# Two-layer attention and FFN kernel: the order of the layer-1 setup and of the routing weights

**Profiler page.** One profiled execution on the slowest core, in us unless ns is written; L12 is line 12 of the kernel. 1 busy time (PEld: TensorE's weight loads), 2 busy tenths in 40 slices (PEclk: granted clock), 3 DMA queues, 4 the chain that ended last, 5 costly groups with the idle time before them and its releaser, 6 DMA issues.

```text
span 1128.3 us, 27570 instructions
## 1 busy us (share of the span) xinstructions
PE 859.1 (76%) x11828; PEld 553.6 (49%) x11848; DVE 705.0 (62%) x1299; ACT 578.5 (51%) x920; POOL 397.9 (35%) x247
## 2 busy tenths in 40 slices
PE   4988996679777897649977889757977778652966
PEld 2566774245346675316434677423633667420433
DVE  6557777556646778565843777766572478763651
ACT  2225774552354776453354487554345478542354
POOL 6103752033510754012811365203370077400720
PEclk8898997689998999669988799877998989675998
DMA  7901110098022211049204111008802221007400
GB/s 268 278 4 40 41 60 2 0 261 290 2 59 67 68 48 33 1 155 310 87 6 111 43 56 41 21 1 257 282 5 58 67 69 59 21 1 239 135 4 10
DMA packets 51641, 100.47 MB, mean 89 GB/s; under 512 B 5960, under 2 KB 39896, under 8 KB 47656
## 3 DMA queue, kind: packets, MB, share of 16 engines
q1 hardware_dynamic: 51520, 98.72, 29.2%
HBM read 68.85 MB, written 29.85 MB: 87 GB/s over the span
## 4 chain that ended last, share of the span: by engine, by line
PE 49%; DVE 22%; ACT 12%; DMA 6%; issue 6%; POOL 4%; SPq 1%; DVEq 0%; ACTq 0%; POOLq 0%
PE PS L675 6%; PE PS L655 5%; PE PS L660 5%; DVE R L1545 5%; POOL RG L541 3%; PE PS L912 3%; PE PS L742 3%; ACT RG L1282 3%; PE PS L863 3%; PE PS L845 3%; PE PS L830 2%; PE PS L777 2%; PE PS L735 2%; PE PS L835 2%; DMA QR<-d_e 2%
## 5 line engine op out<-in xcount | busy, mean ns | idle before, releaser
L541 POOL TENSOR_TENSOR RG<-RG,MB 128x1024 f32<-128x1024 f32 x84 | 199.1, 2402 | 146.7 <-DMA MB<-d_m 146.7
L1545 DVE TRANSPOSE_TENSOR_REDUCE R<-RG 128x32 f32<-128x1024 f32 x128 | 158.1, 1240 | 82.3 <-ACT RG L1179 79.9
L1179 ACT ACTIVATE RG<-PS 128x512 f32<-128x512 f32 x256 | 145.8, 600 | 100.7 <-PE PS L742 78.0
L1136 ACT ACTIVATE RG<-RG 128x1024 f32<-128x1024 f32 x128 | 135.5, 1062 | 30.2 <-POOL RG L541 19.7
L1708 DVE TENSOR_REDUCE M<-PS 128x1 f32<-128x512 f32 (+3 forms) x176 | 104.7, 637 | 58.0 <-PE PS L865 57.5
L1282 ACT ACTIVATE RG<-PS 128x384 f32<-128x384 f32 (+1 forms) x192 | 89.8, 543 | 55.5 <-PE PS L898 55.0
L777 PE MATMUL PS<-RG,VP 128*32 128x64 f32 x4096 | 92.9, 240 | 30.1 <-ACT RG L1136 29.4
L735 PE MATMUL PS<-QBD,KS 128*128 128x64 bf16 x2048 | 101.2, 198 | 12.8 <-DMA QR<-d_e 11.1
L742 PE MATMUL PS<-QR,ET 128*128 128x32 bf16 x2560 | 105.2, 194 | 0.5 <-issue 0.5
L735 PEld LDWEIGHTS PS<-QBD,KS 128*128 128x128 bf16 x2048 | 87.0, 102 | 35.9 <-issue 27.2
L777 PEld LDWEIGHTS PS<-RG,VP 128*32 128x32 f32 x4096 | 72.1, 122 | 61.1 <-ACT RG L1136 37.6
(11 more groups left out here) (257 smaller groups left out, 1539.7 us busy)
## 6 DMA issues: line engine op xcount, KB each, us to landing
MB<-d_m SPq DMA_DIRECT2D x28, 512.0 KB, 3.8
MB<-d_w SPq DMA_DIRECT2D x16, 512.0 KB, 4.4
RG<-d_w SPq DMA_DIRECT2D x16, 512.0 KB, 12.5
d_c<-RG SPq DMA_DIRECT2D x28, 256.0 KB, 4.7
KS<-d_k SPq DMA_DIRECT2D x16, 384.0 KB, 5.8
QR<-d_e SPq DMA_DIRECT2D x8, 768.0 KB, 8.3
KS<-d_c SPq DMA_DIRECT2D x8, 768.0 KB, 8.5
QR<-d_c SPq DMA_DIRECT2D x8, 768.0 KB, 9.2
```

Of the source, the lines that this page charges most:

```text
L541: nc.gpsimd.tensor_tensor(tile, tile, MB[:, u % 2, :], ALU.subtract).then_inc(sub_pool, 1)
L1136: A(tile, tile, ACT.Exp, scale=1.0 / sqrt(HD)).then_inc(p_ready, 1)
L1179: A(tile[:, :, g * NQ:(g + 1) * NQ], bank(B_S + n % NSB).rearrange("p (h q) -> p h q", h=H), ACT.Copy).then_inc(sc_copied, 1)
L1545: V.tensor_reduce(R1[:, kb, :], tile.rearrange("p (a c) -> p a c", c=32), AX.X, ALU.max, apply_transpose=True).then_inc(red_done, 1)
```

**Old kernel.**

- time, median of 3 runs: 1134.81 us (1134.55 to 1135.58)
- profiled execution, its time / its span: 1131.02 us / 1128.3 us
- TensorE matmul busy: 859.1 us (76%)
- VectorE busy: 705.0 us (62%)
- ScalarE busy: 578.5 us (51%)
- GpSimd busy: 397.9 us (35%)
- TensorE clock granted, mean: 0.882 of full speed
- chain that ended last, by engine: PE 49%, DVE 22%, ACT 12%, DMA 6%, issue 6%
- spread into `MB`, 512 KB, issue to landing: 4.4 us (median of 16)
- spread into `RG`, 512 KB, issue to landing: 12.5 us (median of 16)

**Reference program.**

```python
# layer 1, attention: amplitude and phase of queries and keys
q_amp = softplus(x @ Wq_amp.T);  q_phi = pi * tanh(x @ Wq_phi.T)       # keys alike
q_amp = q_amp / sqrt(mean(q_amp * q_amp, axis=-1) + eps)
q_cos, q_sin = q_amp * cos(q_phi), q_amp * sin(q_phi)
scores = (q_cos @ k_cos + q_sin @ k_sin) / sqrt(HEAD_DIM) * exp(score_log_scale)
# layer 1, FFN: top 2 of 8 experts, and a shared FFN
scores = softmax(xt @ gate_w.T);  top_vals, idx = top_k(scores, 2)
xs = xt[:, None, :] * weights[:, :, None]
for e in range(8):
    h = silu(xs @ w1[e].T + b1[e]);  x2 = h @ w2[e].T + b2[e];  x3 = xs @ w3[e].T + b3[e]
    y = y + sum(x2 * x3 * (idx == e))
z = silu(xt @ sw1.T) * (xt @ sw2.T) @ sw3.T
```

**Change tried.** In the setup of layer 1 ScalarE takes the logarithms of softplus ahead of the two sine operations, and the second step of the shared FFN (`shared1(1)`, a SiLU) comes between them. VectorE finds the second expert, and builds the weights, after the parts of the cosines and sines; with another batch to come, this falls after the first subtraction of that batch's setup. TensorE turns the weights after step 11 of the next batch's FFN, and in the last batch after the shared FFN. The queue of DMAs takes up the weights and all four first spreads after the loads of the stacked parts. GpSimd splits the next batch's keys ahead of its first two products with spreads.

```diff
--- before.py
+++ after.py
@@ -121,6 +121,7 @@
 NM_AT = (24, 44)
 HEAD_AT = {(33, 35, 37, 38, 41, 43)[n] if n < 6 else 38 + n: n for n in range(16)}
 NSLOT1 = 54
+AT_WEIGHTS = 3
 SPLIT_BEFORE = (0, 2, 3, 5)
 EXPERT_AT = {e: (a, a + 1, a + 4, a + 4) for e, a in enumerate(range(0, 32, 4))}
 AT_STATS, AT_NORM, AT_TURN, AT_TURNED, AT_LOGITS, AT_ROUTE = 44, 47, 49, 50, 51, 52
@@ -425,10 +426,6 @@
                 sp.wait_ge(sub_dve, due(sub_dve, b))
                 sp.wait_ge(sub_pool, due(sub_pool, b))
 
-                sp.wait_ge(wt_r, due(wt_r, b))
-                sp.dma_start(d_w.rearrange("e a s -> (e a) s"), WT[:, :]).then_inc(dw_out, 16)
-                sp.wait_ge(dw_out, due(dw_out, b))
-
                 def spread(e):
                     if e >= 4:
                         sp.wait_ge(xs_r, due(xs_r, b, e - 3))
@@ -438,8 +435,6 @@
                     sp.dma_start(spread_of(e).rearrange("p a s -> p (a s)"),
                                  d_w[e:e + 1].rearrange("e a s -> e (a s)").to_broadcast([P, 2 * S])).then_inc(wb_in[e % 4], 16)
 
-                spread(0)
-                spread(1)
                 sp.wait_ge(parts1, due(parts1, b, 1))
                 for first, n, part in K_RUNS:
                     for c in range(first, first + n):
@@ -456,7 +451,10 @@
                     if half_ == 0:
                         sp.wait_ge(dc_q, due(dc_q, b))
                     sp.dma_start(QL[0:ROWS, hs, :], d_c[0, :, :, :, hs, :].rearrange("c u d h s -> (c u d) h s")).then_inc(l1_in[half_], 16)
-                for e in range(2, 4):
+                sp.wait_ge(wt_r, due(wt_r, b))
+                sp.dma_start(d_w.rearrange("e a s -> (e a) s"), WT[:, :]).then_inc(dw_out, 16)
+                sp.wait_ge(dw_out, due(dw_out, b))
+                for e in range(4):
                     spread(e)
                 if not last:
                     setup_out(b + 1)
@@ -567,11 +565,11 @@
                     pool.wait_ge(c3_r, due(c3_r, b, e + 1))
                     nc.gpsimd.tensor_tensor(C3[e % 2], C3[e % 2], spread_of(e)[:, 1, :], ALU.mult).then_inc(c3m_r, 1)
 
-                weighted(0)
-                weighted(1)
                 if not last:
                     for piece in range(2):
                         split_keys(b + 1, piece)
+                weighted(0)
+                weighted(1)
                 for e in range(E):
                     if e + 2 < E:
                         weighted(e + 2)
@@ -628,7 +626,7 @@
 
                 if c:
                     pe.wait_ge(amp_r, due(amp_r, c - 1))
-                    pe.wait_ge(wt_r, due(wt_r, c - 1))
+                    pe.wait_ge(lg_read1, due(lg_read1, c - 1))
                 mm(bank(B_MISC), w("WqT"), XT0[:, :], start=True, stop=True).then_inc(proj_q, 1)
                 mm(bank(B_PV), w("WkT"), XT0[:, :], start=True, stop=True).then_inc(proj_k, 1)
 
@@ -812,6 +810,12 @@
                     pe.wait_ge(h1_r, due(h1_r, b, s))
                 mm(bank(B_H), w("tsw1", s * P, P), XT[:, :], start=True, stop=True)
                 mm(bank(B_U), w("tsw2", s * P, P), XT[:, :], start=True, stop=True).then_inc(hu1_ps, 1)
+
+            def weights_turned(b):
+                pe.wait_ge(wm_r, due(wm_r, b))
+                for t in range(T):
+                    last = nc.tensor.transpose(PS[0:2 * E, B_PV, t * P:(t + 1) * P], WMK[:, t, :], w("ident"))
+                last.then_inc(wt_ps, 1)
 
             def ffn1_shared_out(b):
                 pe.wait_ge(h1_r, due(h1_r, b))
@@ -1024,15 +1028,17 @@
                     pe.wait_ge(tp_sb, due(tp_sb, b, n + 1))
                     pe.wait_ge(sq_r, due(sq_r, b, n + 1))
                     mm(bank(B_S + n), w("mean8"), SQ[:, t, :], start=True, stop=True).then_inc(msq_ps, 1)
-                pe.wait_ge(wm_r, due(wm_r, b))
-                for t in range(T):
-                    last = nc.tensor.transpose(PS[0:2 * E, B_PV, t * P:(t + 1) * P], WMK[:, t, :], w("ident"))
-                last.then_inc(wt_ps, 1)
                 ffn1_shared_out(b)
                 if more:
                     project(b + 1)
                     for s in range(TAIL_STEPS, FFN_STEPS):
                         ffn_one(b + 1, s)
+                        if s == TAIL_STEPS + AT_WEIGHTS:
+                            pe.wait_ge(qk_sb, due(qk_sb, b + 1))
+                            weights_turned(b)
+                else:
+                    weights_turned(b)
+                if more:
                     ffn_out(b + 1, E)
                     pe.wait_ge(hh_ready, due(hh_ready, b + 1))
                 pe.wait_ge(lnsq_r, due(lnsq_r, b))
@@ -1202,8 +1208,6 @@
                 for n, t in enumerate(ORDER1):
                     act.wait_ge(abz_r, due(abz_r, b, n + 1))
                     A(EX[:, t, :], NAB[:, t, :], ACT.Exp, scale=-1.0).then_inc(ex_r, 1)
-                act.wait_ge(tp_sb, due(tp_sb, b))
-                A(ATP, TP, ACT.Abs).then_inc(abs_r, 1)
                 act.wait_ge(lge_r, due(lge_r, b))
                 A(EQ[:, :, :], KEY[:, :, :], ACT.Exp).then_inc(lgx_r, 1)
 
@@ -1232,17 +1236,22 @@
                         act.wait_ge(y_c, due(y_c, b, e - 1))
                     A(C3[e % 2], bank(B_U), ACT.Identity, bias=w("b3", e, 1)).then_inc(c3_r, 1)
 
+                def square(n):
+                    act.wait_ge(amp_r, due(amp_r, b, n + 1))
+                    A(SQ[:, ORDER1[n], :], EX[:, ORDER1[n], :], ACT.Square).then_inc(sq_r, 1)
+
                 shared1(0)
-                act.wait_ge(abs_r, due(abs_r, b))
-                A(SI, TP, ACT.Sin, scale=pi).then_inc(cos_r, 1)
-                A(CO, ATP, ACT.Sin, scale=-pi, bias=w("halfpi")).then_inc(cos_r, 1)
                 for n, t in enumerate(ORDER1):
                     act.wait_ge(u_r, due(u_r, b, n + 1))
                     A(LNU[:, t, :], U1[:, t, :], ACT.Ln).then_inc(ln_r, 1)
-                for n, t in enumerate(ORDER1):
-                    act.wait_ge(amp_r, due(amp_r, b, n + 1))
-                    A(SQ[:, t, :], EX[:, t, :], ACT.Square).then_inc(sq_r, 1)
-
+                act.wait_ge(tp_sb, due(tp_sb, b))
+                A(ATP, TP, ACT.Abs).then_inc(abs_r, 1)
+                square(0)
+                shared1(1)
+                A(SI, TP, ACT.Sin, scale=pi).then_inc(cos_r, 1)
+                square(1)
+                act.wait_ge(abs_r, due(abs_r, b))
+                A(CO, ATP, ACT.Sin, scale=-pi, bias=w("halfpi")).then_inc(cos_r, 1)
                 for n, t in enumerate(ORDER1):
                     act.wait_ge(msq_ps, due(msq_ps, b, n + 1))
                     A(RT[:, t, :], bank(B_S + n), ACT.Ln, bias=epsc).then_inc(lnsq_r, 1)
@@ -1255,7 +1264,6 @@
                 for n, t in enumerate(ORDER1):
                     act.wait_ge(rest1_r, due(rest1_r, b, n + 1))
                     A(PARTS1[:, t, 1, :, :], R4[:, t, :, :], ACT.Copy).then_inc(mid1_r, 1)
-                shared1(1)
                 if more:
                     for s in range(TAIL_STEPS, FFN_STEPS):
                         if s - TAIL_STEPS in SPLIT_BEFORE:
@@ -1656,23 +1664,17 @@
                     link(V.tensor_tensor(C1[:, t, :], LNU[:, t, :], C1[:, t, :], ALU.subtract))
                     V.scalar_tensor_tensor(out=EX[:, t, :], in0=bank(AMP_BANK[t]), scalar=0.0, in1=C1[:, t, :],
                                            op0=ALU.max, op1=ALU.add).then_inc(amp_r, 1)
-                without(LG[:, :, :], OH1[:, :, :])
-                first_max(LG[:, :, :], m2[:, :], OH2[:, :, :])
-                wmk = WMK[:, :, :].rearrange("p t (e a) -> p t a e", a=2)
-                link(V.tensor_tensor(wmk[:, :, 1, :], OH1[:, :, :], OH2[:, :, :], ALU.add))
-                V.tensor_tensor(wmk[:, :, 0, :], WM[:, :, :], wmk[:, :, 1, :], ALU.mult).then_inc(wm_r, 1)
                 dve.wait_ge(cos_r, due(cos_r, b))
                 dve.wait_ge(amp_r, due(amp_r, b))
                 for n, t in enumerate(ORDER1):
                     V.tensor_tensor(CS4[:, t, 0, :], EX[:, t, :], CO[:, t, :], ALU.mult)
                     last = V.tensor_tensor(CS4[:, t, 1, :], EX[:, t, :], SI[:, t, :], ALU.mult)
                 link(last)
+                shared_hh(1)
                 for n, t in enumerate(ORDER1):
                     dve.wait_ge(rt_r, due(rt_r, b, n + 1))
                     V.tensor_tensor(CS4[:, t, :, :], CS4[:, t, :, :], RT[:, t, None, :].to_broadcast([P, 2, S]), ALU.mult
                                     ).then_inc(cs_r, 1)
-                dve.wait_ge(wt_ps, due(wt_ps, b))
-                V.tensor_copy(WT[:, :], PS[0:2 * E, B_PV, :]).then_inc(wt_r, 1)
                 for n, t in enumerate(ORDER1):
                     dve.wait_ge(hi1_r, due(hi1_r, b, n + 1))
                     dve.wait_ge(cs_r, due(cs_r, b, n + 1))
@@ -1681,15 +1683,33 @@
                     dve.wait_ge(mid1_r, due(mid1_r, b, n + 1))
                     dve.wait_ge(rest1_r, due(rest1_r, b, n + 1))
```

(20 more changed lines are left out.)

**After the run.** The kernel now needs 2.4% more time.

| | before | after |
|---|---|---|
| time, median | 1135.19 us (1134.55 to 1138.22, 4 runs) | 1163.68 us (1157.70 to 1164.89, 4 runs) |
| profiled execution, its time / its span | 1131.02 / 1128.3 us | 1164.38 / 1161.9 us |

The changed kernel is slower: ratio 1.0239, 95% interval 1.0205 to 1.0272, or 28.5 us by the medians. The profiled executions differ by 33.4 us, as the one before was quicker than its median.

A forecast was written before the change was run, and what follows sets the result against it. It took TensorE's idle 10.91 us as the gain and the full DMA queues (share 1.03) as the limit: three batches -3 us, last batch +9 us, sum +6 us, so 1141 us, range 1131 to 1148.

The forecast's parts named there:

- The last batch: Layer 1 setup without an FFN to hide behind: write lands near 1046, expert 0 starts about 1052, not 1042.52; 8 to 9 us lost.
- 1 us given back at expert 2: Last batch: the old order lost some of the delay at expert 2 anyway, so 8 to 9 us remain.
- the setup's and the loads': Setup of layer 1: parts finish 0.7 us later; in the last batch the write, queued behind 768 KB loads, lands near 1046.
- The first three batches: Layer 1 setup handing over to the next batch's FFN: 1 us gained per batch, 3 us in all.
- a gap of about 2.5 us in the queue: DMA queues, first three batches: the weights' round trip, now in the middle of the transfers, opens this gap.
- the time at which expert 4's spread is needed: GpSimd, first batch: spread moves from about 277 to 282, wanted at 279; its use before was taken as 281.97.
- the clock: TensorE, next batch's FFN: third step near 4 us sooner, minus about 1 us for weight transposes; no slower clock was counted.

**Why the prediction had the direction right and the size wrong.**

The forecast was 1141 us, 6 us slower; the kernel took 1163.68 us, 28.5 us slower by the medians, far outside the range of 1131 to 1148.

**The main cause.** The routing weights' write, 32 KB, and the first two of their spreads, 512 KB each, stood behind four 768 KB loads in the one DMA queue, and the queue's issuer waited for the write before it issued anything else. With that order alone put into the new setup (and GpSimd's new order), and all the arithmetic of the weights left early, the kernel took 1165.04 us (1.0261 of before, interval 1.0234 to 1.0288): the whole loss. With the write early again and only the spreads behind the loads it took 1144.91 us; with the spreads early as well, and GpSimd in its old order, 1132.54 us. So by the medians the write's place costs 20.1 us and the spreads' 12.4 us, and by the profiled executions 14.7 and 17.2 us: both cost, and which costs more is not settled. The write held the issuer for 6.5, 8.1, 7.6 and 11.15 us in the four batches; in the kernel before it landed in 1.6 us. Each time it landed 0.2 us behind the last of the loads, and the queue ran dry around that time: in the first batch the engines' share was 0.46 in the 5 us around it, and 1.03 before. The Trainium skill, "DMA: Bandwidth & Descriptors", section "Queues, rings and completion order", says that each DMA engine takes descriptors in ring order and that a completion lands only behind every earlier write of that engine; the trace agrees, as the write in the last batch took seven times its usual 1.6 us behind 768 KB loads.

What this does to the first three batches shows in the time at which GpSimd starts the product with expert 4's spread, in us from the start of each batch's setup:

| kernel | time | batch 0 | batch 1 | batch 2 |
|---|---|---|---|---|
| before (no wait) | 1135.19 | 78.6 | 77.7 | 77.8 |
| new setup alone | 1132.54 | 75.9 | 74.3 | 74.9 |
| with the first spreads late | 1144.91 | 78.7 | 77.5 | 75.7 |
| with the write late, too | 1165.04 | 81.5 | 80.5 | 79.9 |
| changed kernel | 1163.68 | 80.1 | 81.7 | 80.5 |

In all but the first row GpSimd waited for that spread.

**The last batch: right mechanism, size 13.5 us and not 8 to 9.** The prediction had the write queue behind the loads and delay expert 0 from 1042.52 to about 1052, with 1 us given back at expert 2. Measured from the first product of the setup, expert 0 came 13.3 us later (61.0 against 47.7 us), and expert 2 was still 13.4 us later (71.9 against 58.5): nothing was given back. The terms that were too small are the setup's and the loads'. The prediction had the write land at 1046, which is 51.2 us after the first product of the setup. That is earlier than the last load had landed before (52.8 us), though the write was to stand behind it. In the changed kernel the loads landed at 55.1 us, and the first spread was issued at 55.3, about 4 us later than forecast. The loads were late because the parts were: they went out 2.9 us later than before (31.4 against 28.5 us), where the prediction had 0.7. One more table load ahead of them, 1.28 us, and about 1.5 us of slower first products make most of that. The Trainium skill, "ScalarE activation tables: per-element evaluation and per-set limits", section "What a function is on this engine", has 1283 ns between functions of different sets and no switch within one; the trace agrees: 1.28 us each, and none between the SiLU and the sine behind it. The new setup alone lengthened the last stage by 3.5 us, and the weights' late place alone by 10.2 us; together they make the 13.5 but for 0.2 us. With the weights at their old place in the last batch alone the kernel took 1148.45 us, and the last stage fell from 136.9 to 127.4 us.

**The first three batches: forecast 1 us gained each, measured 2.5, 3.9 and 6.6 us lost.** Here even the sign was wrong, so the direction of the whole came out right through the last batch. That the issuer's wait would open a gap of about 2.5 us in the queue was right. Two other steps failed.

First, the time at which expert 4's spread is needed, and how late it comes. The prediction took GpSimd's product at 281.97 us of the kernel before for the one with that spread; it was expert 5's. Expert 4's was at 278.30, 3.7 us sooner, and its spread had landed at 275.7, so that it had 2.6 us to spare and not 5. The prediction had the spread come 5 us later. Counted from the start of each setup, it landed 4.0, 8.4 and 9.4 us later (80.0, 81.6 and 80.4 us against 76.0, 73.2 and 71.0). GpSimd waited 3.82, 5.16 and 4.14 us for it, and its product with expert 7's spread, the last of the row, was 2.7, 6.5 and 3.9 us later than before. An early FFN makes the experts start sooner, and so turns each microsecond of a late spread into a wait.

This is why the parts do not add: the setup alone gives 2.8 us, the weights' late place alone costs 14.5 us (1149.83), both together 28.5 us. In the last batch they do add, as said. In the first three stages together the setup alone gave 10.4 us and the weights' late place alone cost 3.1 us, but both cost 13.0 us. With the old setup, whose FFN comes later, GpSimd waited at most 1.4 us for expert 4's spread, and the write held the issuer for only 2.4 to 3.3 us.

Second, the clock, which the prediction put at nothing. It had the third step of the next batch's FFN start near 4 us sooner, and all but 1 us of that reach the first score product. The step did start 5.9, 3.5 and 3.7 us sooner (37.6, 39.2 and 39.0 us after the start of the setup). But in the first batch it began after 3.76 us without work, and its pairs of products took 2.08, 1.71, 1.71 and 1.24 us: 6.7 us where four at 0.86 take 3.4. The granted clock was 0.57 from 238 to 243 and 0.74 in the next 5 us; that is half speed, 1.2 of 2.4 GHz, for most of it. The gain at the first score product shrank to 2.4, 1.2 and 1.4 us (65.5 to 65.8 us after the setup's start; 67.0 to 67.8 before). When the weights' work was taken back out of this stretch, the first score came at 62.8 to 63.2 us, but the kernel was no faster, since expert 4's spread was then waited for.

**The setup's order was sound.** Alone it took 1132.54 us against 1135.34 us (0.9973, interval 0.9951 to 0.9994). The first score product comes 4 to 5 us sooner in each of three batches, of which the stages keep 1.4, 6.0 and 3.0 us, and the last batch loses 3.5 us, having no FFN.

**What stays open.** The profiled stretches outside layer 1 differ by up to 7.4 us between the kernels (570.2 to 577.6 us over seven profiles), and do not follow the changes; no run isolated them. Why the loss grows from the first to the third batch (2.5, 3.9, 6.6 us) was not separated either, nor how much of it is waits and how much the slower products behind them. GpSimd's new order was never run by itself: it is in the 12.4 us of the late spreads.

**What to carry to other kernels.**

A small write that must land before the next issue belongs ahead of bulk transfers, even if its data then have to be ready sooner: it landed here 0.2 us behind the last load in front of it, and while the issuer waited the queue ran dry. When work is put "behind" a transfer, look which batch has nothing to hide it with; here the last one paid half. When one part of a change makes a consumer start sooner and the other makes its data come later, price them together, from the row of that very use: count the uses (expert 0, 1, 2, ...) in the timeline before taking one.

**What the runs showed of the hardware that I had not expected.**

- Issuing the 32 KB write 4.4 us earlier (43.7 and not 48.1 us after the start of the setup) did not bring the spread behind it forward: that was issued at 56.0 us and not at 54.6. The write landed 0.2 us behind the last of the 768 KB loads either way, so its time was set by what stood in the queue.
- After a wait of 3.76 us TensorE's products came back at half rate, 2.08 us a pair against 1.02. After one of 3.22 us, at expert 4, the first pair took 1.10 us and the next two 1.71 and 1.86; from 283 to 288 and from 288 to 293 us the granted clock was 0.85 and 0.81. So one late spread is paid for in clock as well.
